# A one-core transformer layer: the tokens routed to experts in two parts, and half of the shared feed-forward placed behind the experts

**Profile.** How to read it: one execution, slowest core, us unless ns; L and a number is a source line. 1 busy time by engine, 2 the same in 40 slices (tenths; PEclk the granted TensorE clock), 3 DMA queues, 4 the chain that set the end, 5 groups by cost and what they waited for, 6 DMA issues and landing times.

```text
span 555.8 us, 14401 instructions
## 1 busy us (share of the span) xinstructions
PE 496.4 (89%) x4952; PEld 337.5 (61%) x4953; DVE 394.5 (71%) x1038; ACT 190.7 (34%) x589; POOL 198.9 (36%) x302
## 2 busy tenths in 40 slices
PE   7997999899999999999898999999999299999900
PEld 7674756566666666666554666665456278888700
DVE  3798898999999999998543788887743135555425
ACT  2344332243332333333222555553300045555400
POOL 4001214111122222222214676764377435555520
PEclk9999999999999999999996999999999789999955
DMA  7999578977887888863148876700023334444258
GB/s 282 346 348 331 173 214 280 296 231 232 292 263 252 281 278 286 287 250 102 33 121 240 252 216 184 234 0 2 30 97 106 113 112 134 124 141 140 62 189 264
DMA packets 67296, 108.65 MB, mean 195 GB/s; under 512 B 8195, under 2 KB 49077, under 8 KB 67256
## 3 DMA queue, kind: packets, MB, share of 16 engines
q1 hardware_dynamic: 60840, 97.70, 55.8%
q0 software_dynamic: 3792, 8.43, 4.3%
q10 hardware_dynamic: 2624, 1.97, 1.1%
HBM read 85.31 MB, written 24.72 MB: 198 GB/s over the span
## 4 chain that ended last, share of the span: by engine, by line
PE 68%; DMA 8%; POOL 7%; DVE 6%; issue 6%; ACT 3%; SPq 1%; ACTq 0%; POOLq 0%; DVEq 0%
PE banks L1065 16%; PE banks L1041 15%; PE banks L1424 8%; POOL rows_by_expert L711 6%; DMA ring<-in_ctx_dram 4%; PE banks L1436 4%; PE banks L1053 3%; PE banks L1078 3%; PE banks L1418 2%; PE banks L1000 2%; DVE ctxT L1529 2%; PE banks L1181 2%; PE banks L1174 2%; DMA xn_all<-expert_out 2%; PE banks L1197 2%
## 5 line engine op out<-in xcount | busy, mean ns | idle before, releaser
L1529 DVE STREAM_TRANSPOSE ctxT<-ring 128x832 f32<-128x832 f32 x128 | 121.7, 1009 | 4.6 <-DMA ring<-in_ctx_dram 4.5
L1041 PE MATMUL banks<-ctxT,qT_all 32*64 32x416 f32 (+2 forms) x2048 | 93.0, 498 | 1.9 <-issue 1.1
L1065 PE MATMUL banks<-ring,prob 128*64 128x256 f32 (+1 forms) x832 | 93.6, 381 | 0.7 <-ACT prob L795 0.7
L1065 PEld LDWEIGHTS banks<-ring,prob 128*64 128x64 f32 (+1 forms) x832 | 58.5, 137 | 31.6 <-issue 4.2
L1041 PEld LDWEIGHTS banks<-ctxT,qT_all 32*64 32x64 f32 x2048 | 56.6, 131 | 29.9 <-issue 12.6
L611 POOL TENSOR_TENSOR var<-mv,eps 128x1 f32<-128x1 f32 x32 | 6.3, 196 | 168.0 <-DVE mv L1574 115.9
L717 POOL DMA_INDIRECT expert_out<-prob,dest x47 | 46.2, 984 | 46.2 <-DVE prob L1892 28.0
L808 ACT ACTIVATE prob<-banks,negmax 128x416 f32<-128x416 f32 (+2 forms) x80 | 41.1, 531 | 30.3 <-DVE negmax L1551 30.3
L1424 PE MATMUL banks<-ring,ctxT 128*128 x188 | 50.4, 392 | 0.3 <-ACT ctxT L919 0.3
L1885 DVE TENSOR_TENSOR ctxT<-banks,ctxT 128x128 f32<-128x128 f32 x47 | 13.7, 292 | 42.0 <-ACT ctxT L922 42.0
L795 ACT COPY prob<-banks 128x512 f32<-128x512 f32 x64 | 27.5, 514 | 39.0 <-PE banks L1053 38.9
(11 more groups left out here) (245 smaller groups left out, 883.1 us busy)
## 6 DMA issues: line engine op xcount, KB each, us to landing
ring<-in_ctx_dram SPq DMA_DIRECT2D x48, 1024.0 KB
qT_all<-q_by_pair SPq DMA_DIRECT2D x56, 128.0 KB, 8.9
ctxT<-rows_by_expert SPq DMA_DIRECT2D x47, 129.0 KB, 2.1
rows_by_expert<-blank SPq DMA_DIRECT2D x12, 387.0 KB, 3.7
mid<-stage SPq DMA_DIRECT2D x31, 128.0 KB, 2.3
ring<-in_ctx_dram SPq DMA_DIRECT2D x16, 130.0 KB
ctxT<-mid SPq DMA_DIRECT2D x16, 128.0 KB, 2.3
qT_all<-mid SPq DMA_DIRECT2D x16, 128.0 KB, 2.6
```

The source lines that it names most:

```text
L1041: last = pe.matmul(S[a][64 * b:64 * b + 64, 0:KW[a]], q_rep[mine, r, c, 64 * b:64 * b + 64], ctxT[mine, c, b, 0:KW[a]], start=c == 0, stop ...
L1065: last = pe.matmul(U[64 * b:64 * b + 64, 0:D], probT[0:rows, k, 64 * b:64 * b + 64], ring[0:rows, r, b, k, :], start=k == 0, stop=k == KT)
L1529: dve.transpose(ctxT[:, c].rearrange("p b (k j) -> p (b k) j", j=Q), ring[:, r].rearrange("p b k c -> p (b k) c")[:, :, columns(c):columns ...
```

**Timings so far.**

| quantity | value |
|---|---|
| median of 3 executions | 556.26 us (554.28 to 561.02) |
| profiled execution, its own time | 557.57 us |
| profiled execution, span | 555.8 us |
| TensorE matmul busy | 496.4 us (89%) |
| VectorE busy | 394.5 us (71%) |
| GpSimd busy | 198.9 us (36%) |
| ScalarE busy | 190.7 us (34%) |

**Computes.**

```python
def _moe_forward(x, router_w, router_bias, up_proj, gate_proj, down_proj, sh_gate, sh_up, sh_down):
    flat = x.reshape(Bb * Tt, D)
    logits = flat @ router_w.T
    topk_scores, topk_idx = jax.lax.top_k(logits + router_bias, TOPK)
    topk_scores = jax.nn.softmax(topk_scores, axis=-1)
    combine = jnp.zeros((N, N_EXPERTS), flat.dtype)
    combine = combine.at[jnp.arange(N)[:, None], topk_idx].add(topk_scores)
    up_all = jnp.einsum('nd,kde->nke', flat, up_proj)
    gate_all = jnp.einsum('nd,kde->nke', flat, gate_proj)
    hidden = jax.nn.silu(gate_all) * up_all
    down_all = jnp.einsum('nke,ked->nkd', hidden, down_proj)
    out = jnp.einsum('nk,nkd->nd', combine, down_all)
    sh_hidden = jax.nn.silu(flat @ sh_gate.T) * (flat @ sh_up.T)
    return out + sh_hidden @ sh_down.T
...
x = x + cross_attention(layernorm(x), ctx, ...)   # with a layer norm at its end
x = x + token_attention(layernorm(x), ...)        # keys and values pooled over the sequence
x = x + _moe_forward(layernorm(x), ...)
```

**Modification.** The tokens are routed in two parts of eight groups. During turns 8 to 15 of the token attention VectorE finds the best experts, the counts and the rows of the first part, with router products that TensorE makes one group a turn from turn 5 on. GpSimd scatters the first part from the end of its loop on, and the second part after the last normalisation. The second part's tokens first fill the rows that the first part left open in its last tile of each expert, then take new tiles. Two of the four quarters of the shared feed-forward (`LATE = 2`) run behind the experts, and their results are added after those of the experts. The output chunks become four times four groups. The loops of turns 8 to 15 are written out.

```diff
     GB = P // NL
-    CHUNKS = (4, 5, 5, 2)
+    CHUNKS = (4, 4, 4, 4)
+    LATE = 2
...
+    PARTS = 2
+    PG = NG // PARTS
+    PC = PG * TOPK
+    LOGITS_AT = 272
...
+            for g in range(NG - KV_RING, NG):
+                sp.wait_ge(vrep_done, g - (KV_RING - 1))
+                load_group(g, g % KV_RING)
+                load_expert(g + (NE - NG))
...
-                sp.wait_ge(mixed_ready, TOPK * (n + 1))
+                if n < LATE:
+                    sp.wait_ge(mixed_ready, TOPK * (n + 1))
+                else:
+                    sp.wait_ge(shared_added, 4 * (n + 1))
...
+            def shares(h):
+
+                part = slice(PG * h, PG * h + PG)
+                pool.wait_ge(mix_ready, (3 + TOPK) * h + 3)
+                for k in range(TOPK):
+                    pool.tensor_copy(n2[k][:, part, D + 1], mix[:, k, part]).then_inc(mix_ready, 1)
+                pool.wait_ge(mix_ready, (3 + TOPK) * (h + 1))
+                pool.wait_ge(n2a_ready, PG * h + PG)
+                pool.wait_ge(n2b_ready, PG * h + PG)
+
+            def scatter(groups):
+                for g in groups:
+                    for k in range(TOPK):
+                        c = g * TOPK + k
+                        pool.indirect_dma_start(rows_dram, bass.IndirectOffsetOnAxis(ap=place_i[:, c:c + 1], axis=0),
+                                                n2[k][:, g, :], None).then_inc(scattered, 16)
+
             with pool.Fori(4, NG) as i:
                 turn(i)
+            shares(0)
+            pool.wait_ge(blanked, 16 * 8)
+            pool.wait_ge(dest_ready, TOPK)
+            pool.wait_ge(place_ready, 1)
+            scatter(range(0, 1))
             turn(NG, ahead=False)
-            pool.wait_ge(x2_ready, NG - 3)
-            pool.memset(keep, 1.0).then_inc(dest_ready, 1)
+            scatter(range(1, 2))
             turn(NG + 1, ahead=False)
-            pool.wait_ge(dest_ready, TOPK + 1)
-            pool.memset(keep[:, :, 0:1], 0.0).then_inc(dest_ready, 1)
+            scatter(range(2, 3))
             deviation2(NG - 2)
             deviation2(NG - 1, 1)
             copy_rows(NG - 2)
             copy_rows(NG - 1, n2_last)
-
-
-            pool.wait_ge(mix_ready, 3)
-            for k in range(TOPK):
-                pool.tensor_copy(n2[k][:, :, D + 1], mix[:, k, :]).then_inc(mix_ready, 1)
-            pool.wait_ge(mix_ready, 3 + TOPK)
-            pool.wait_ge(blanked, 16 * (NG - KV_RING + 1))
-            pool.wait_ge(place_ready, 1)
-            pool.wait_ge(n2a_ready, NG)
-            pool.wait_ge(n2b_ready, NG)
-            pool.wait_ge(dest_ready, TOPK)
-            for g in range(NG):
-                if g == FIRST:
-                    pool.wait_ge(place_ready, 2)
-                for k in range(TOPK):
-                    c = g * TOPK + k
-                    pool.indirect_dma_start(rows_dram, bass.IndirectOffsetOnAxis(ap=place_i[:, c:c + 1], axis=0),
-                                            n2[k][:, g, :], None).then_inc(scattered, 16)
+            scatter(range(3, PG))
+
+            shares(1)
+            pool.wait_ge(place_ready, 2)
+            scatter(range(PG, PG + FIRST))
+            pool.wait_ge(place_ready, 3)
+            scatter(range(PG + FIRST, NG))
...
+            with act.Fori(2, NG // 2 - 1) as it:
                 for p in range(2):
                     turn(it * 2 + p, p)
+            gap_raised(0)
+            for i in range(NG - 2, NG):
+                turn(i, i % 2)
...
+            gap_raised(1)
+
+            def shared_gates(q):
                 for hc in range(DH):
                     act.wait_ge(shared_up_done, 2 * DH * q + hc + 1)
                     if q >= 1:
                         act.wait_ge(shared_hid_ready, DH * (q - 1) + hc + 1)
                     act.activation(sh_silu[:, hc, :], bank[1 + hc][:, :], ACT.Silu).then_inc(shared_silu, 1)
+
+            for q in range(LATE):
+                shared_gates(q)
...
+            for q in range(LATE, 4):
+                shared_gates(q)
...
+            def router_rows(g):
+
+                pe.wait_ge(n2T_copied, DH * g + DH)
+                if g % 4 == 0 and g:
+                    pe.wait_ge(logits_ready, g // 4)
+                at = LOGITS_AT + (g % PG) * NE
+                for k in range(DH):
+                    last = pe.matmul(bank[5][:, at:at + NE], n2T[k][:, g * P:g * P + P], router_T[:, k, :],
+                                     start=k == 0, stop=k == DH - 1)
+                last.then_inc(logits_done, 1)
+
...
+            def places_of(h, rank, total):
+
+                pe.wait_ge(chosen_ready, 3 * h + 2)
+                pe.matmul(rank, not_below[:, :], chosen[:, :, 1:PC + 1], start=True, stop=False)
+                pe.wait_ge(chosen_ready, 3 * h + 3)
+                pe.matmul(total, ones[:, :], counted[h][:, :, PC], start=True, stop=True).then_inc(before_done, 1)
+                pe.matmul(rank, ones[:, :], counted[h][:, :, 1:PC + 1], start=False, stop=True).then_inc(before_done, 1)
+
+            def turn(i, r, round_, first=False, ahead=True, back1=True, back2=True, back3=True, back4=True, back5=True,
+                     route=None, places=False, placed=False):
...
+                    if places:
+                        places_of(0, bank[3][:, D:2 * D].rearrange("p (e c) -> p e c", e=NE), bank[2][:, D:D + NE])
+                    if placed:
+                        pe.wait_ge(place_step, 1)
...
+                    if route is not None:
+                        router_rows(route)
                     group_scores(i - 1, 1 - p)
...
+            for i in range(KV_RING + 1, NG):
+                turn(i, i % KV_RING, i // KV_RING, route=i - 5, places=i == NG - 2, placed=i == NG - 1)
...
+            places_of(1, bank[7][:, 0:NE * PC].rearrange("p (e c) -> p e c", e=NE), bank[0][:, 0:NE])
             shared_half(0, 1, 0)
             shared_half(0, 1, 1)
-            for q in range(1, 4):
+            for q in range(1, LATE):
                 shared_up(q)
                 shared_down(q - 1)
-            shared_down(3)
+            shared_down(LATE - 1)
...
-            pe.wait_ge(shared_added, NG)
-            pe.wait_ge(place_ready, 2)
...
+            for s in range(SLOTS // ROWS * ROWS, SLOTS + 2):
                 turn(s, s % ROWS, s // ROWS, s < SLOTS, s < SLOTS + 1, s < SLOTS + 2)
+            shared_half(LATE, 0, 0)
+            back(SLOTS - 1, (SLOTS - 1) % 2, expert_of(SLOTS - 1))
+            shared_half(LATE, 0, 1)
+            shared_half(LATE, 1, 0)
+            shared_half(LATE, 1, 1)
+            pe.wait_ge(y_ready, SLOTS)
+            for q in range(LATE + 1, 4):
+                shared_up(q)
+                shared_down(q - 1)
...
+            def logits_of(n):
+
+                at = LOGITS_AT + 4 * (n % 2) * NE
+                dve.wait_ge(logits_done, 4 * n + 4)
+                dve.tensor_tensor(logits[n // 2][:, 4 * (n % 2):4 * (n % 2) + 4, :],
+                                  bank[5][:, at:at + 4 * NE].rearrange("p (g e) -> p g e", e=NE),
+                                  rbias_b[:, :].unsqueeze(1).broadcast_to([P, 4, NE]), ALU.add).then_inc(logits_ready, 1)
...
+            def choices(h):
+
+                dve.wait_ge(best_at_ready, PG * h + PG)
+                mine = best_f[:, PG * h:PG * h + PG, :]
+                dve.tensor_copy(mine, best_at[h][:, :, 0:TOPK]).then_inc(chosen_ready, 1)
+                dve.wait_ge(chosen_ready, 3 * h + 1)
+                wide = [P, NE, PC]
+                dve.tensor_tensor(chosen[:, :, 1:PC + 1], mine.rearrange("p g k -> p (g k)").unsqueeze(1).broadcast_to(wide),
+                                  lane[:, :].unsqueeze(2).broadcast_to(wide), ALU.is_equal).then_inc(chosen_ready, 1)
+                dve.wait_ge(chosen_ready, 3 * h + 2)
+                dve.tensor_tensor_scan(counted[h].rearrange("p e c -> p (e c)"), keep.rearrange("p e c -> p (e c)"),
+                                       chosen.rearrange("p e c -> p (e c)"), 0.0, ALU.mult, ALU.add).then_inc(chosen_ready, 1)
...
+            def first_places():
+
+                dve.wait_ge(before_done, 2)
+                tiles_of(bank[2][:, D:D + NE])
+                tiles_counted(0, tiles_n[:, 0, :])
+                first_rows(0)
+                some = [P, NE, PC]
+                dve.scalar_tensor_tensor(place[0], first_row[:, 0, :].unsqueeze(2).broadcast_to(some), float(P),
+                                         bank[3][:, D:2 * D].rearrange("p (e c) -> p e c", e=NE),
+                                         ALU.mult, ALU.add).then_inc(place_step, 1)
+                dve.wait_ge(place_step, 1)
+                dve.tensor_tensor(place[0], place[0], chosen[:, :, 1:PC + 1], ALU.mult).then_inc(place_step, 1)
+                dve.wait_ge(place_step, 2)
+                dve.tensor_reduce(place_f[:, 0:PC], place[0].rearrange("p e c -> p c e"), AX.X, ALU.add).then_inc(place_step, 1)
+                dve.wait_ge(place_step, 3)
```

(151 more changed lines are left out.)

136 lines of the change are left out of this document (38 added, 98 removed).

**Estimate beforehand.** From token attention's end to the first expert tile, GpSimd's 32 serial scatters (about 40 us) were taken as the bound. Terms: -16 + 5 + 3 + 4 = -4 us, giving 551.5 us, 8 times in 10 between 539 and 562.

**Effect.** The edit cost 1.4% of the run time.

The changed kernel took 567.93 us (median of 10 executions, 561.72 to 572.78); the kernel before, beside it, took 559.0 us (10 executions, 554.28 to 563.81). The ratio is 1.0137, with a 95% interval of 1.0079 to 1.0195: 1.4% slower, some 7.7 us, and outside the predicted range.

The account below looks back on a forecast made before the run.

Parts of the forecast that it names:

- The saving behind the last row: Scatters by expert: 33 us queue after the last row copy, started about 9 us earlier than the 40 us one; some 16 us saved.
- The turns of the token attention: Token attention: router products, maxima, indices and places on TensorE and VectorE lengthen eleven turns by about 5 us in all.
- strongest slower way: VectorE's insertions break lockstep with TensorE, turns stretch by over 10 us, the tail by 8 us; about 564 us.
- The last turns: Between the last turns, three pairs of scatters hold GpSimd 7.6 us where normalisation needs it; about 3 us shows.
- The end of the kernel: After the expert outputs land: eight more VectorE additions and a last chunk of four groups instead of two, about 4 us.

**Why the prediction was wrong.**

**The main cause.** What the early scatters won was spent in the token attention. 16.8 us were saved between the last normalised row and the end of the last scatter by expert, but from turn 5 to that row the kernel became 20.5 us longer: 2.6 us in eight turns with little but router products, 11.3 us in turns 13 to 15, and 6.6 us in the last turns. The 11.3 us, the largest of these, came because VectorE did its routing work right ahead of the addition that TensorE waits for: 9.2 us of VectorE's time in three turns, during which TensorE stood idle for 6.9 us. Of the 9.2 us, 3.3 us was no work at all: three small instructions, of 0.16 to 0.18 us by themselves, took 0.82 to 1.51 us, until a 2.06 us GpSimd product beside them ended. With the routing work moved behind that addition the three turns took 20.2 us instead of 27.4, and the kernel 557.27 us, 1.0066 of the kernel before instead of 1.0137. With GpSimd's product left out for the last four groups, and the routing work where it was, they took 22.4 us, and the kernel 559.52 us against 568.21 us for the changed kernel on the same chip, 1.0028 of the kernel before instead of 1.0175. The remainder is the end of the kernel: the late half of the shared feed-forward lengthened the experts and the tail by 6.4 us.

**The saving behind the last row** (forecast: 13 and 20 us of scatters in place of 40 us, begun about 9 us sooner relative to the last row, so 16 us) was right: 16.8 us.

**The turns of the token attention** (forecast: "router products, maxima, indices and places put there lengthen eleven turns by about 5 us in all") is the step that failed. It was 13.9 us: 2.6 in eight turns, and 11.3 in three. The forecast set the cost by the busy time that was left, TensorE's 14.28 and VectorE's 13.22 of 15 us, and did not ask where in the order of VectorE's turn the work was put. It was put at the end of a turn, ahead of the addition that opens the next one, and that is what TensorE waits for. And at that point GpSimd is in its longest instruction, which held three small instructions of that work. Of the 11.3 us, 7.2 go when the work stands behind the addition, and 4.1 stay. The forecast's own strongest slower way, that the insertions break the lockstep with TensorE and the turns stretch by over 10 us, came true; it was taken as unlikely.

**The last turns** (forecast: three pairs of scatters hold GpSimd for 7.6 us, about 3 us of that shows) grew by 6.6 us. In the trace the first pair shows with 1.7 us, the time by which GpSimd's step of the normalisation began behind VectorE's input to it; the others show with next to nothing. A fourth small instruction was held there (1.78 us), but GpSimd's step stood behind the pair in any case, so it did not set the time. With the three pairs moved away that turn was 1.7 us shorter, but the last turns as a whole took 24.0 us, no less than the 23.2 and 25.4 us of the changed kernel. TensorE's clock was below 1.00 in all of these (0.62 from 390 to 400 us in the changed kernel, 1.00 in the kernel before). What made the rest of the 6.6 us stays open.

**The lower clock.** TensorE's clock fell from 1.00 to 0.85, 0.84 and 0.62, stretch by stretch, with idle times of 1.2, 1.8 and 3.8 us in three turns. It looked like half of the loss, since its value products went from 0.69 to 1.19 us. With matmuls filling those idle times the clock stayed at 1.00 through turn 15, the three turns still took 25.3 us, and the kernel 563.89 us, 1.0174 of the kernel before. So at most some 2 us of the three turns were the clock's: without those matmuls they took 25.9 to 27.4 us.

**The end of the kernel** (forecast: 4 us) was about right in the tail, 5.0 us, and left out 1.4 us in the experts: TensorE's first late products, 1.7 us from 536.43 us on, stand in its order ahead of the last expert's down product, in the chain of waits. With the late half of the shared part alone the tail grew by 5.6 us and the kernel took 1.014 of the kernel before, with an interval of 1.0036 to 1.0243, as much as with the whole change. The routing in two parts without the late half was not run. By an estimate it would have been no better: in the changed kernel TensorE ended the early half at 441.2 us and had the first expert rows at 450.9, so the other half's 21 us of products there would have held up the experts by some 12 us, against the 6.4 us that the late half cost.

**What to carry to other kernels.**

Before moving work into a stage because its engine has idle time there, find in the timeline of that engine which instruction other engines wait for at each point of its order, and put the work behind it: here three turns took 7.2 us less with the same instructions a few places further on. Look also at what GpSimd runs at that point, since a VectorE instruction of 8 columns took as long as the GpSimd instruction beside it still had to run, up to 1.5 us instead of 0.16. A change that wins on one path and adds at the end of the program is best costed as two changes: each half here had its own price, and only the trace by stages showed both.

**What the runs showed of the hardware.**

VectorE instructions whose operands are in SBUF waited for a GpSimd instruction that had begun before them, to within 0.05 us of its end: a cast, an addition of a constant and two operations on two tensors, of 8 or 16 columns, in two executions of the changed kernel (0.82, 1.51 to 1.77, 1.50 to 1.51, 1.78 us) against 0.15 to 0.18 us without the overlap. The four MAX8 of 16 columns that ran beside the same product took 0.41 us together, as they did elsewhere, and a product of two tensors with one of them in PSUM, begun at 372.47 us beside the GpSimd instruction of 372.32 us, took 0.60 us as it does elsewhere. The Trainium skill, "SBUF — State Buffer", section "Who interferes with whom", says that a VectorE instruction with two SBUF inputs contends with a GpSimd instruction that reads SBUF, that one in a mode that uses two ports, which a cast or an operation with a scalar can enter, contends with GpSimd as well, and that the one that issues first gets the shared pair of ports for its whole instruction while the other is fully blocked. The trace agrees, with a hold of up to 1.6 us.

The granted clock of TensorE fell from 1.00 (2.4 GHz) to 0.85, 0.84 and 0.62 in the three stretches of 10 us from 370 us on, in which TensorE was busy for 7.92, 6.01 and 9.44 us, with idle times of 1.23, 1.82 and 3.83 us ahead of the additions that it waited for. In the kernel with the late half alone it was 0.50 (1.2 GHz) from 430 to 440 us, where TensorE had been idle since 416 us.
